# VectorE 32x32 block transposes in place of matmul turns at the end of an attention layer, with planes in (image, channel) order from there on

### What does this kernel compute?

```python
def _merge_h(t, h, w):
    b = t.shape[0]
    cp = t.shape[-1] // w
    return t.reshape(b, HEADS, h, w, cp).transpose(0, 1, 4, 2, 3).reshape(b, HEADS * cp, h, w)

def _merge_w(t, h, w):
    b = t.shape[0]
    cp = t.shape[-1] // h
    return t.reshape(b, HEADS, w, h, cp).transpose(0, 1, 4, 3, 2).reshape(b, HEADS * cp, h, w)
...
attn1 = softmax(einsum('bnid,bnjd->bnij', q1, k1))
out3 = einsum('bnij,bnjd->bnid', attn1, v1) + q1
attn2 = softmax(einsum('bnid,bnjd->bnij', q2, k2))
out4 = einsum('bnij,bnjd->bnid', attn2, v2) + q2
out3 = _merge_h(out3, h, w)
out4 = _merge_w(out4, h, w)
return _proj(out3, proj_w, proj_b) + _proj(out4, proj_w, proj_b) + residual
```

### What was edited?

The turns on TensorE, the copies to `img` and the sum of both turned images go. VectorE transposes 32x32 blocks of `attn_c` and `attn_r` into the memory of `xrow` and `xcol`, in 8 instructions for each. The projection takes these blocks as moving operand, with weights `outblk` that are zero outside of the block they serve: four matmuls of 512 columns for each chunk, two for each half of the output's partitions, the columns' first and then the rows'. A chunk is now 16 rows by 32 columns. Its result comes out in (image, channel) order, so x is loaded a second time in that order, the permutation in the blur's transposes becomes the identity, `mix` is written by one instruction where there were two, and the output is stored with one DMA for a quarter where there were two.

```diff
+            sp.wait_ge(centred, CHUNKS)
+            sp.dma_start(x0[:], d["x"].rearrange("b c h w -> (b c) (h w)")).then_inc(x_again, 16)
...
-    columns = attn_c[:].rearrange("p b n w -> p w (b n)")
-    rows = attn_r[:].rearrange("p b n h -> p h (b n)")
+    outblk, outblk_in = out_weights
+    turned_c, turned_r = turned
+    columns = attn_c[:].rearrange("p (q b) n w -> p q w (b n)", q=2)
+    rows = attn_r[:].rearrange("p (q b) n h -> p q h (b n)", q=2)
+    HALF_H, HALF_W, STRIP = H // 2, W // 2, 16
+
+    def corner(g):
+
+        strip, right = divmod(g, 2)
+        return STRIP * strip, HALF_W * right, strip // 2, right
 
     def on_tensor(pe, wait_attention):
         def project(g):
-            pe.wait_ge(summed, g + 1)
-            pe.matmul(ps[:, g, :], projblk[:], img[:, BANK * g:BANK * g + BANK],
-                      start=True, stop=True).then_inc(projected, 1)
-
-        def turn(planes, g):
-            for hh in range(ROWS):
-                for cp in range(CP):
-                    mm = pe.matmul(ps[64 * cp:64 * cp + 64, g, W * hh:W * hh + W],
-                                   planes[:, ROWS * g + hh], ident[:, 64 * cp:64 * cp + 64],
-                                   start=True, stop=True)
-            mm.then_inc(turned, 1)
-
-        wait_attention(pe, 0)
+            top, left, low, right = corner(g)
+            first = top - HALF_H * low
+            for q in range(2):
+                pe.matmul(ps[64 * q:64 * q + 64, g, :], outblk[:, low, :],
+                          turned_c[:, q, left:left + HALF_W, first:first + STRIP].rearrange("p w h -> p h w"),
+                          start=True, stop=False)
+            for q in range(2):
+                mm = pe.matmul(ps[64 * q:64 * q + 64, g, :], outblk[:, right, :],
+                               turned_r[:, q, top:top + STRIP, :], start=False, stop=True)
+            mm.then_inc(projected, 1)
+
+        pe.wait_ge(outblk_in, 16)
+        pe.wait_ge(cols_turned, 2 * 4)
         for g in range(CHUNKS):
-            if g == 6:
-                wait_attention(pe, 1)
-            turn(columns, g)
-        for g in range(CHUNKS):
-            pe.wait_ge(copied_v if g % 2 == 0 else copied_s, g // 2 + 1)
-            turn(rows, g)
-            if g > 0:
-                project(g - 1)
-        project(CHUNKS - 1)
...
+            if g % 2 == 0:
+                pe.wait_ge(rows_turned, 2 * (g // 2) + 2)
+            project(g)
...
-        wait_attention(dve, 0)
-        copy_columns(dve, dve.tensor_copy, 0, copied_v)
-        dve.wait_ge(copied_v, CHUNKS // 2)
-        dve.wait_ge(copied_s, CHUNKS // 2)
+        wait_attention(dve, 1)
+        for j in range(4):
+            for q in range(2):
+                part = slice(STRIP * j, STRIP * j + STRIP)
+                dve.transpose(turned_c[:, q, part], columns[:, q, part]).then_inc(cols_turned, 1)
 
         def add(g):
+            top, left, low, right = corner(g)
             dve.wait_ge(projected, g + 1)
             dve.scalar_tensor_tensor(
-                out=pad[:, R + ROWS * g:R + ROWS * g + ROWS, R:R + W],
-                in0=ps[:, g, :].rearrange("p (h w) -> p h w", w=W), scalar=bias2[:, 0:1],
-                in1=x0[:, BANK * g:BANK * g + BANK].rearrange("p (h w) -> p h w", w=W),
+                out=pad[:, R + top:R + top + STRIP, R + left:R + left + HALF_W],
+                in0=ps[:, g, :].rearrange("p (h w) -> p h w", w=HALF_W), scalar=bias2[:, 0:1],
+                in1=x0[:].rearrange("p (h w) -> p h w", w=W)[:, top:top + STRIP, left:left + HALF_W],
                 op0=ALU.add, op1=ALU.add).then_inc(added, 1)
-        for g in range(CHUNKS):
-            dve.wait_ge(turned, CHUNKS + g + 1)
-            part = img[:, BANK * g:BANK * g + BANK]
-            dve.tensor_tensor(part, part, ps[:, g, :], ALU.add).then_inc(summed, 1)
-            if g > 0:
-                add(g - 1)
+        dve.wait_ge(x_again, 16)
+        for j in range(4):
+            for q in range(2):
+                part = slice(STRIP * j, STRIP * j + STRIP)
+                dve.transpose(turned_r[:, q, part], rows[:, q, part]).then_inc(rows_turned, 1)
+            if j > 0:
+                add(2 * j - 2)
+                add(2 * j - 1)
+        add(CHUNKS - 2)
         add(CHUNKS - 1)
...
         for j in range(4):
             cb = 4 * k + j
             tr = pe.transpose(ps[:, bank, P * j:P * j + P],
-                              tile[s][:, cb].rearrange("p r c -> p (r c)"), perm[:])
+                              tile[s][:, cb].rearrange("p r c -> p (r c)"), ident[:])
...
-        for cp in range(CP):
-            ins = dve.tensor_tensor(mix[:, :, cp, HALF * i:HALF * i + HALF, :],
-                                    nt[:, :, :, HEADS * cp:HEADS * cp + HEADS],
-                                    spread(rz[:].unsqueeze(3), [P, 4, HALF, HEADS]), ALU.mult)
-        ins.then_inc(mixed, 1)
+        dve.tensor_tensor(mix[:, :, HALF * i:HALF * i + HALF, :], nt[:, :, :, 0:C],
+                          spread(rz[:].unsqueeze(3), [P, 4, HALF, C]), ALU.mult).then_inc(mixed, 1)
...
-                    for cp in range(CP):
-                        sp.dma_start(out[cp][:, cols], result[64 * cp:64 * cp + 64, cols]).then_inc(stored, 16)
-                sp.wait_ge(stored, 16 * 4 * CP)
+                    sp.dma_start(out[:, cols], result[:, cols]).then_inc(stored, 16)
+                sp.wait_ge(stored, 16 * 4)
...
+    outblk = np.zeros((CP, 2, 32, 2, HALF, C), np.float32)
+    for cp in range(CP):
+        for k in range(2):
+            for q in range(32):
+                outblk[cp, k, q, k, q // HEADS] = pw[:, CP * (q % HEADS) + cp]
+    a["outblk"] = outblk.reshape(P, 2, 64)
```

More of the change, by code:

```diff
@@ L88, in build @@
         later = {}
-        for name, shape in (("gmask", [P, 2, BLK * BLK]), ("perm", [P, P]),
+        for name, shape in (("gmask", [P, 2, BLK * BLK]), ("outblk", [P, 2, 64]),
                             ("g1_gband", [P, 2, BLK * BLK]), ("g1_w1", [P, 2, P]), ("g1_w2", [P, 2, 32]),
@@ L103, in build @@
             const_in = sem("const_in")
+            x_again = sem("x_again")
             with ExitStack() as ln:
                 l0_norm(nc, sem, lambda n, s: sb(ln, n, s), d, ident, vec, pad_a, ps, x0,
-                        xrow, xcol, toep, pair, beta, projblk, const_in, later, band)
+                        xrow, xcol, toep, pair, beta, projblk, const_in, later, band, x_again)
             o1c = sb(l0, "o1c", [P, HEADS, B, W])
@@ L114, in build @@
             with ExitStack() as hd:
-                after = l0_out(sem, lambda n, s: sb(hd, n, s), ident, vec, ps, x0, attn_c, attn_r,
-                               projblk, pad_a, xrow[:].rearrange("p n b h -> p (n b h)"))
+                after = l0_out(sem, lambda n, s: sb(hd, n, s), vec, ps, x0, x_again, attn_c, attn_r,
+                               later["outblk"], pad_a,
+                               [t[:].rearrange("p n b h -> p (n b h)").rearrange("p (q a l) -> p q a l", q=2, l=32)
+                                for t in (xrow, xcol)])
                 l0_attention(nc, sem, lambda n, s: sb(hd, n, s), ident, ps,
@@ L141, in l0_norm @@
 def l0_norm(nc, sem, sb, d, ident, vec, pad_a, ps, x0, xrow, xcol, toep, pair, beta,
-            projblk, const_in, later, band):
+            projblk, const_in, later, band, x_again):
     centre = sb("centre", [P, P])
@@ L713, in _, with l0_out @@
             heads_of(pool, pool_head)
-def l0_out(sem, sb, ident, vec, ps, x0, attn_c, attn_r, projblk, pad, img):
+def l0_out(sem, sb, vec, ps, x0, x_again, attn_c, attn_r, out_weights, pad, turned):
     bias2 = sb("bias2", [P, 1])
[L722 to L725, removed]
+    cols_turned = sem("o_cols_turned")
+    rows_turned = sem("o_rows_turned")
     projected = sem("o_projected")
@@ L764, in on_scalar @@
+            mm.then_inc(projected, 1)
+        pe.wait_ge(outblk_in, 16)
+        pe.wait_ge(cols_turned, 2 * 4)
+        for g in range(CHUNKS):
+            if g % 2 == 0:
+                pe.wait_ge(rows_turned, 2 * (g // 2) + 2)
+            project(g)
     def on_scalar(act, wait_attention):
         wait_attention(act, 0)
-        copy_columns(act, act.copy, 1, copied_s)
     def on_vector(dve, wait_attention):
@@ L807, in sem @@
         return sem_(f"{tag}_{name}")
-    names = (tag + "_w1", tag + "_w2", tag + "_gband", "gmask", "perm")
-    w1, w2, gband_in, gmask, perm = (later[name][0] for name in names)
+    names = (tag + "_w1", tag + "_w2", tag + "_gband", "gmask")
+    w1, w2, gband_in, gmask = (later[name][0] for name in names)
     arrived = [later[name][1] for name in names]
@@ L822, in blur @@
     rz = sb("rzb", [P, 4, HALF])
-    mix = sb("mix", [P, 4, CP, B, HEADS])
+    mix = sb("mix", [P, 4, B, C])
     stats = sb("stats", [P, RB, 6])
@@ L948, in pe_low @@
         for k in range(4):
-            px = mix[:, k].rearrange("p c b n -> p (c b n)")
+            px = mix[:, k].rearrange("p b c -> p (b c)")
```

(16 more changed lines are left out.)

### What did one profiled run look like?

One profiled execution on the slowest core, in us unless ns is written; L12 is line 12 of the kernel. 1 busy time (PEld: TensorE's weight loads), 2 busy tenths in 40 slices (PEclk: granted clock), 3 DMA queues, 4 the chain that ended last, 5 costly groups with the idle time before them and its releaser, 6 DMA issues. The chain is left out here.

```text
span 539.1 us, 19085 instructions
## 1 busy us (share of the span) xinstructions
PE 466.5 (87%) x8416; PEld 384.6 (71%) x8416; DVE 384.9 (71%) x625; ACT 268.1 (50%) x366; POOL 44.3 (8%) x64
## 2 busy tenths in 40 slices
PE   4587999985999999978999999749987899999970
PEld 2286999983988898744877778638754587777860
DVE  2794677976888623357899999754833799999962
ACT  2574422424333120027888887730104888888861
POOL 3410000000000000041000040000012000000000
PEclk9889999995999999969999999978996999999995
DMA  8700000000000000000000000000000000000005
GB/s 182 165 1 1 2 2 2 2 1 1 2 3 1 2 1 1 1 0 2 3 4 4 0 0 3 4 2 1 0 0 2 1 4 4 2 0 1 4 4 156
DMA packets 8017, 7.76 MB, mean 14 GB/s; under 512 B 5488, under 2 KB 6800, under 8 KB 7952
## 3 DMA queue, kind: packets, MB, share of 16 engines
q1 hardware_dynamic: 6928, 6.51, 5.0%
q10 hardware_dynamic: 1024, 0.28, 0.3%
HBM read 4.67 MB, written 2.11 MB: 13 GB/s over the span
## 5 line engine op out<-in xcount | busy, mean ns | idle before, releaser
L1068 DVE TENSOR_TENSOR g_wgt<-g_exponents,ps 128x1024 f32<-128x1024 f32 x128 | 151.1, 1206 | 5.1 <-PE ps L913 4.8
L1012 ACT ACTIVATE g_wgt<-g_wgt 128x1024 f32<-128x1024 f32 x128 | 132.2, 1061 | 18.4 <-DVE g_wgt L1068 17.6
L913 PE MATMUL ps<-ident,g_scl 128*128 128x128 f32 x512 | 80.3, 287 | 3.8 <-DVE g_scl L1059 3.6
L928 PEld LDWEIGHTS ps<-g_wgt,g_xt 128*32 128x32 f32 x4096 | 61.6, 111 | 24.0 <-issue 20.9
L928 PE MATMUL ps<-g_wgt,g_xt 128*32 128x64 f32 x4096 | 72.4, 222 | 4.9 <-issue 4.8
L913 PEld LDWEIGHTS ps<-ident,g_scl 128*128 128x128 f32 x512 | 57.4, 141 | 16.6 <-DVE g_scl L1059 4.9
L445 PE MATMUL ps<-projblk,conv_img 128*64 128x64 f32 x1024 | 53.3, 266 | 0.7 <-DVE xcol L495 0.6
L445 PEld LDWEIGHTS ps<-projblk,conv_img 128*64 128x64 f32 x1024 | 52.7, 195 | 1.2 <-DVE xcol L495 1.1
L996 ACT ACTIVATE g_hid<-ps,vec 128x512 f32<-128x512 f32 x32 | 22.0, 688 | 57.0 <-PE ps L872 57.0
L1313 PE MATMUL ps<-high,wb 128*128 128x512 f32 x72 | 30.3, 421 | 5.3 <-DVE rest L1342 5.3
L1313 PE MATMUL ps<-rest,wb 128*128 128x512 f32 x72 | 30.0, 417 | 0.0
(11 more groups left out here) (159 smaller groups left out, 719.4 us busy)
## 6 DMA issues: line engine op xcount, KB each, us to landing
x<-in_x SPq DMA_DIRECT2D x8, 256.0 KB, 6.5
out<-g_result SPq DMA_DIRECT2D x8, 256.0 KB, 4.0
windows<-band SPq DMA_DIRECT2D x4, 256.0 KB, 4.4
c_weight<-in_c_weight SPq DMA_DIRECT2D x1, 576.0 KB, 4.1
g_w<-in_g_w SPq DMA_DIRECT2D x2, 128.0 KB, 2.7
g_gband<-in_g_gband SPq DMA_DIRECT2D x2, 64.0 KB, 2.8
centre<-in_centre SPq DMA_DIRECT2D x1, 64.0 KB, 2.2
ident<-in_ident ACTq DMA_DIRECT2D x1, 64.0 KB
```

What stands on the lines that cost most here:

```text
L913: tr = pe.transpose(ps[:, u % 4, P * k:P * k + P], spread(scl[s][:, k, u:u + 1], [P, P]), ident[:])
L928: mm = pe.matmul(ps[32 * j:32 * j + 32, O_BANK, 64 * cb:64 * cb + 64], xt[(s + t) % 2][:, cb, b, :], wgt[s][b][:, t, cb, :], start=(t == 0 ...
L1012: act.activation(w, w, ACT.Exp).then_inc(weight, 1)
L1068: dve.tensor_tensor(wgt[s][u][:], spread(gband[:].unsqueeze(2), shape), spread(s_in, shape), ALU.mult).then_inc(logit, 1)
```

### How long did it take before?

| | |
|---|---|
| timed runs | 542.53, 543.1, 543.5 us |
| span of the profiled execution | 539.1 us |
| TensorE busy | 466.5 us (87%) |
| VectorE busy | 384.9 us (71%) |
| ScalarE busy | 268.1 us (50%) |
| GpSimd busy | 44.3 us (8%) |
| mean granted TensorE clock | 0.938 |

### What happened to the run time?

The edit saved 3.6% of the run time.

The changed kernel takes 523.54 us, the median of four runs (521.29 to 524.81 us); beside it the kernel before took 542.82 us (540.81 to 543.5 us). The ratio is 0.9643 with a 95% interval of 0.9613 to 0.9674: 19.3 us less. The two profiled executions have spans of 539.1 and 522.3 us, 16.8 us apart, and it is these 16.8 us that the traces can divide. In every run whose span is on record the time is about 1.8 us above the span, so the trace of the kernel before is of an execution of some 540.9 us (an estimate), near the lowest of its four. Of the 19 runs of the kernel before that stand beside four of the experiments, two much longer ones (546.14 and 2201.41 us) are left out of the ratios.

What follows compares the result with a forecast made beforehand. TensorE's strided turns were taken to bound the first layer's end; 543.1 us less 15.6 us for that stage and 2 us for g_mix gave 525.5 us, between 516 and 538 us, faster by over 0.2% at 0.89.

Steps and rivals of the forecast that it cites:

- the stage: End of the first layer, turning and projecting attention results: ends at 215 us instead of 230.6 us, 15.6 us earlier.
- Turns bound by their stride: Old end of first layer: TensorE bounds it; 512 turning instructions reading at stride 64 cost 74 ns each, against 33 contiguous.
- VectorE's transposes: End of first layer: 16 transposes of 128x512 at 0.7 to 1.0 us each; ten done at 195 us, when TensorE may start.
- The halves overlap: Projection of the first layer: matmuls in alternating column halves overlap, so 32 of 512 columns take about 14 us.
- The strided moving operand: Projection's column matmuls: moving operand read at a stride of 32 elements adds an estimated 3 us.
- The low clock: Projection after TensorE sat idle over 10 us: a lowered granted clock adds some 3 us.
- The joined stores: Output at the kernel's end: half as many stores for the same bytes give nothing.
- The joined write of g_mix: Both blurs: VectorE's 64 writes of g_mix at 286 ns become 32 larger ones, perhaps 2 us less.
- The strongest way to the other side: Projection: strided operand costs 74/33 as much and halves don't overlap; eight groups about 51 us, time 557 us; slower 0.09.

### Why was the prediction right, and where its terms were off?

Forecast were 525.5 us, between 516 and 538 us; measured were 523.5 us, against 542.8 us before. The main cause of the measured gain is the stage that turns and projects the attention results. It went from 45.9 to 32.7 us. With that stage alone put back into the changed kernel the time was 538.9 us, against 541.6 us for the kernel before beside it and 523.5 us for the changed kernel in its own runs. The forecast gain, 17.6 us, fits the 19.3 us of the medians and the 16.8 us of the two traces, but in part by luck: the stage gave 2.3 us less than forecast, and a term that was put at nothing, the stores, gave 3.1 us.

**Turns bound by their stride: right.** The prediction said that the old stage is bound by TensorE, because its 512 turning instructions read their stationary operand at a stride of 64 elements (74 ns each, against 33 ns contiguous). With the same 512 instructions reading contiguously the stage took 24.3 us in place of 46.5 us, from the last attention result to the first blur, and they took 30 to 35 ns each. Their number did not set the stage's length. The Trainium skill has a note on this in "SBUF — State Buffer", section "Door 1: The DMA port swizzle": SBUF has lines of 16 bytes, and an access that goes to a new line each time pays for it. The runs agree: a stride of 256 bytes cost a factor of 2.3 (39.0 us against 16.7 us for the 512). Strides within one line were not tried.

**VectorE's transposes: right.** Predicted were 0.7 to 1.0 us each and a start of TensorE 10.3 us after the attention. The first eight took 7.47 us, 0.93 us each, and TensorE started behind the tenth, 9.6 us after the attention.

**The halves overlap: right.** Predicted were 14 us for the 32 matmuls without the stride. With a contiguous operand four instructions of 512 columns took 0.86 us, two for each half; with all of them in one half, two took 0.88 us. Eight chunks of eight such instructions are 13.8 us. The Trainium skill's "TensorEngine Tiling (Array Packing)", "When to Use Tiling", gives a factor of 2 for a stationary operand of 64 columns, and the runs agree.

**The strided moving operand: mis-sized.** The prediction allowed 3 us for it. Its instruction takes 0.87 to 0.92 us where the contiguous one takes 0.44 us, and with four such instructions for a chunk, two at a time, that is 0.9 us for each of eight chunks, 7.2 us. With that operand read contiguously the stage was 6.0 us shorter; the first chunk gained next to nothing, as it ran at half clock. That two halves read at once is not the reason for the price: with all matmuls in one half the strided instruction took 0.85 us.

**The low clock: mis-sized the other way.** The prediction allowed 3 us for it. These are the windows of the changed kernel (busy us and instructions by engine, PEclk, DMA share, GB/s):

```profile
188.10:201.80 13.70, 4.83 (x12) 1.62 (x14) 11.32 (x13) 0.00 (x0) 0.00 (x0) 0.50 0.00 0
201.80:222.00 20.20, 18.54 (x56) 4.82 (x52) 10.68 (x13) 0.10 (x1) 1.67 (x3) 1.00 0.00 1
```

The clock did stand at 0.50 (1.2 GHz) when the first chunk ran, after TensorE had been idle since 185 us. But only the rows' instructions felt it: four took 1.68 us (198.75 to 200.43 us) against 0.88 us at full clock. The columns' four took 1.78 us at either level (196.97 to 198.75 at half, 205.71 to 207.49 at full): here the slower clock cost the strided instructions nothing. The price was 0.8 us. The errors of 4.2 us and 2.2 us partly cancelled; the add behind the last matmul, about 1 us, was not in the sum, and TensorE's start came 0.7 us early. The stage ended 32.7 us after the attention where 30.3 us were forecast.

**The joined stores: a term left out.** The prediction said that half as many stores of the same bytes give nothing. They gave 3.1 us. The DMA views of the end, in 40 slices, first of the kernel before (slices of 0.3 us), then of the changed one (slices of 0.2 us):

```profile
DMA  0000000899968999757898876899784982000000
GB/s 0 0 0 0 0 0 0 191 218 191 177 137 273 328 355 382 246 150 246 328 355 273 273 191 205 314 382 341 287 205 137 355 341 96 14 0 0 0 0 0
```

```profile
DMA  0000009999999999999999999999999900000000
GB/s 0 0 0 0 0 0 430 389 410 369 451 389 389 410 410 410 410 389 369 471 369 410 389 471 348 369 430 451 389 430 369 369 0 0 0 0 0 0 0 0
```

The stores of 64 partitions each moved 137 to 382 GB/s, by turns, and those of 128 partitions hold about 400 GB/s. The same 2.10 MB took 28 slices before, 8.4 us, and 26 after, 5.2 us. Alone in the kernel before, joining them shortened the stretch from the first store to the end from 10.1 to 6.9 us. The Trainium skill has a rule that bears on this in "SBUF — State Buffer", section "Door 1: The DMA port swizzle": partitions 0 to 63 reach only 8 of 16 ports, all 128 reach 16, so for large transfers a DMA over half the partitions has about half the rate. Here the eight stores of 64 partitions, some in flight together, came above that half at times, but not to the steady 400 GB/s. The rows of the stores' queue, before and then after, show another difference:

```profile
529.04 6.72 SPq L1145 DMA_DIRECT2D out<-g_result  x8
```

```profile
515.38 2.88 SPq L1141 DMA_DIRECT2D out<-g_result  x4
```

Eight stores took 6.72 us to issue and four 2.88 us. The low rate at the start, 177 to 218 GB/s in slices where the DMA engines were 90% busy or more, speaks for the partitions and against the issuing, but no run halved the number of stores without joining the partitions: which of the two gives the 3.1 us is not shown.

**The joined write of g_mix: half as large as said.** 2 us were forecast. Two writes of 128 elements take 0.49 us together and one of 256 takes 0.42 us; that is some 2 us less work for VectorE over 32 such pairs, as forecast. But a row of the blur went only from 13.51 to 13.44 us, about 0.5 us for each blur and 1 us in all.

**What the forecast did not hold.** The rest lies mostly in three places: the ends of the two blurs, and the convolution in the first layer. The windows of the kernel before and then of the changed one, around the end of the first blur:

```profile
346.00:359.00 13.00, 6.89 (x208) 5.43 (x205) 5.15 (x13) 4.00 (x6) 0.00 (x0) 0.87 0.01 3
```

```profile
331.00:344.10 13.10, 7.26 (x276) 5.84 (x276) 8.41 (x14) 7.59 (x10) 0.00 (x0) 1.00 0.01 3
```

From the last `g_wgt` product of VectorE to its statistics it is 13.15 us before, with a stretch at half clock, and 9.97 us after, without. The clock is only part of these 3.2 us. TensorE's instructions there, in the kernel before and then in the changed one:

```profile
346.27 0.47 PE L928 MATMUL ps<-g_wgt,g_xt 128*32 128x64 f32 x17
348.44 0.87 PE L928 MATMUL ps<-g_wgt,g_xt 128*32 128x64 f32 x47 [1.71 <-issue]
```

```profile
335.01 1.10 PE L928 MATMUL ps<-g_wgt,g_xt 128*32 128x64 f32 x64
```

In the middle of a group of 64 instructions TensorE stood still for 1.71 us and waited for nothing that the profile shows. All four traces with the 512 turning instructions (before, with the stage put back, with only the stores joined, with the turns read contiguously) have this gap in the same place, 1.2 to 1.7 us after the 17th of 64, and none of the four without them has it. With the turns read contiguously the end of the blur took 11.8 us at a granted clock of 1.00 throughout, 1.8 us more than the changed kernel's. The half-clock stretch by itself, without the gap, cost about 1.5 us: 11.5 us for the same end, in the first blur with the columns read contiguously and in the second blur of the changed kernel (9.96 us before). So the gap goes with the old turns, and part of the gain lies there and not in the stage; what makes it is not settled.

A third half-clock stretch, at 44.8 us, costs the changed kernel 1.7 us in the first layer's convolution. The three places come to 0.0 us together (-3.2, +1.5, +1.7). With a start of that convolution 1.2 us later and small differences of -0.5 us they leave +0.7 us, and so they hide inside a sum that fits: -13.4 for the stage, -3.1 for the store, -1.0 for g_mix, +0.7 for the rest, 16.8 us less.

Where the half-clock stretches fall is not settled either, and no edit is needed to move them. The kernel before alone, on one chip, took 537.6 to 538.5 us in six runs, at a mean granted clock of 0.945 to 0.948, and 540.6 to 544.3 us in eleven, at 0.931 to 0.939. The stretch at 44.8 us is not the second load of x: the kernel before with only its stores joined had it without that load, and the changed kernel with the columns read contiguously had the load without it.

The strongest way to the other side, a strided operand that costs twice and halves that don't overlap, was half true: the first part happened, and the second part did not. With both, in the run that forced all matmuls into one half, the time was 541.6 us against 543.3 us for the kernel before beside it (one execution of each), hardly a gain even with the joined stores. Forecast for that case were 557 us, with 51 us for the eight chunks; by the prediction's own figures the matmuls are 47 us of these (0.9 us for a contiguous pair of instructions, 74/33 of that for a strided one), the rest is the low clock's 3 us and about 1 us that it does not name. From TensorE's start to its end the run took 42.3 us, since its instructions cost 0.85 and 0.44 us, and not 1.0 and 0.45 us. The overlap of the halves is what made the change pay.

### What carries over to other kernels?

Before replacing a run of small TensorE turns, divide its time by its instructions and compare with a contiguous operand of the same shape in the same trace: here 22 of 39 us of turns were the price of the stride. Moving the turn to VectorE only pays in full if the new moving operand is contiguous as well; this change still leaves 6 us there. Where the kernel ends on its stores, one store over all 128 partitions in place of two over 64 is worth arranging for: here it gave 3.1 us in the traces.

### What did the runs show of the hardware that was not expected?

A float32 matmul instruction of 512 columns whose moving operand strides 128 bytes takes 0.87 to 0.92 us at a granted clock of 1.00 and 0.89 us at 0.50, while the contiguous one takes 0.44 and 0.84 us: at half clock the stride is nearly free. Two column halves of 64 double the rate for the contiguous operand (four instructions in 0.88 us, and two in one half in 0.88 us) and nearly so for the strided one (four in 1.78 us, two in 1.69 us), so the limit on the strided one lies in each stream and not in what both share. And a kernel's end of a blur can be 1.8 us longer at full clock, with a gap of 1.2 us in which TensorE waited for nothing that the profile shows; the gap was there in the four traces with 512 turning instructions in an earlier stage and in none of the four without them.
